# Early read-back in parts of four sequences, and the expert number loaded at the head of PE's step

**Profiler page.** The page is one execution under the profiler, slowest core; times in us unless marked ns, Lnnn a source line. Parts: engine busy times, 40 slices in busy tenths (PEclk is TensorE's granted clock), DMA queues, the critical chain, the costliest instruction groups (busy, mean ns, idle before and its releaser), DMA issues.

```text
span 667.9 us, 18097 instructions
## 1 busy us (share of the span) xinstructions
PE 601.4 (90%) x4896; PEld 500.9 (75%) x4897; DVE 373.7 (56%) x1242; ACT 404.0 (60%) x1209; POOL 339.1 (51%) x404
## 2 busy tenths in 40 slices
PE   3769898999999889999999999999999999996897
PEld 1447677777776467677789899999999989895863
DVE  1535767888888343724144555555555555453396
ACT  2748999999998444443355555555555555453471
POOL 0069910046777767877434444444444444342493
PEclk9657999999898889999999999999999999998999
DMA  8992000011111111231122222222222225449044
GB/s 174 334 259 103 1 3 2 2 33 35 46 49 48 45 38 44 71 78 47 42 77 58 63 64 62 61 63 63 65 63 59 63 60 140 97 112 231 30 128 119
DMA packets 51396, 52.22 MB, mean 78 GB/s; under 512 B 11171, under 2 KB 43324, under 8 KB 50804
## 3 DMA queue, kind: packets, MB, share of 16 engines
q1 hardware_dynamic: 23272, 26.41, 14.9%
q0 software_dynamic: 10496, 16.95, 8.8%
q10 hardware_dynamic: 17559, 8.00, 5.3%
HBM read 32.42 MB, written 21.00 MB: 80 GB/s over the span
## 4 chain that ended last, share of the span: by engine, by line
PE 53%; ACT 18%; POOL 9%; issue 9%; DMA 7%; DVE 1%; SPq 1%; ACTq 0%; POOLq 0%; DVEq 0%
PE ps L802 19%; PE ps L791 17%; ACT w_flat L877 9%; POOL ordered L471 9%; DMA xg<-ordered 5%; PE ps L606 2%; PE ps L782 2%; PE ps L823 2%; PE ps L619 2%; ACT w_flat L885 2%; ACT q_t L909 2%; DMA w_flat<-xT 2%; PE ps L715 1%; ACT o_t L916 1%; PE ps L543 1%
## 5 line engine op out<-in xcount | busy, mean ns | idle before, releaser
L959 ACT ACTIVATE hg_t<-ps,w_flat 128x128 f32<-128x128 f32 x544 | 155.5, 369 | 151.7 <-PE ps L791 151.0
L508 POOL DMA_INDIRECT results<-pad_v,xg x136 | 131.9, 970 | 177.0 <-DVE pad_v L1332 173.6
L802 PE MATMUL ps<-w_all,hg_t 128*128 x1088 | 152.9, 284 | 12.4 <-issue 9.6
L471 POOL DMA_INDIRECT ordered<-store,slot_u x128 | 134.3, 1050 | 39.2 <-issue 34.6
L802 PEld LDWEIGHTS ps<-w_all,hg_t 128*128 128x128 f32 x1088 | 132.3, 192 | 26.3 <-issue 24.8
L791 PE MATMUL ps<-w_flat 128*128 128x128 f32 x1088 | 145.2, 277 | 0.0
L1313 DVE COPY w_flat<-w_all 128x644 f32 x136 | 88.5, 651 | 82.0 <-issue 81.9
L791 PEld LDWEIGHTS ps<-w_flat 128*128 128x128 f32 x1088 | 133.0, 193 | 0.6 <-issue 0.2
L877 ACT ACTIVATE w_flat<-ps,top_s,krec 121x121 f32<-121x121 f32 x256 | 96.1, 487 | 0.8 <-DVE top_s L1157 0.8
L1332 DVE TENSOR_TENSOR pad_v<-ps,w_flat 128x128 f32<-128x128 f32 x136 | 39.7, 292 | 57.1 <-PE ps L802 54.0
L867 ACT ACTIVATE act_t<-ps,cols_sb 128x484 f32<-128x484 f32 x64 | 40.9, 666 | 39.6 <-PE ps L606 34.6
(11 more groups left out here) (176 smaller groups left out, 785.0 us busy)
## 6 DMA issues: line engine op xcount, KB each, us to landing
xg<-ordered ACTq DMA_DIRECT2D x120, 64.5 KB, 1.8
w_all<-results SPq DMA_DIRECT2D x3, 1792.0 KB
w_all<-re_w SPq DMA_DIRECT2D x4, 1024.0 KB, 8.5
w_all<-re_w SPq DMA_DIRECT2D x16, 256.0 KB, 7.3
results<-pad_v,xg POOLq DMA_INDIRECT x136
ordered<-store,slot_u POOLq DMA_INDIRECT x128
w_all<-results SPq DMA_DIRECT2D x8, 224.0 KB
y<-y_all SPq DMA_DIRECT2D x8, 224.0 KB
```

The lines of the kernel that those rows point to most:

```text
L471: pool.indirect_dma_start(ordered, bass.IndirectOffsetOnAxis(ap=slot_u[:, k, b:b + 1], axis=0), x2_rows[:, b, :], None).then_inc(sorted_in ...
L508: pool.indirect_dma_start(results, bass.IndirectOffsetOnAxis(ap=xg_ids[:, t % U, C:C + 1], axis=0), yg[:, t % R, :], None).then_inc(yg_out ...
L802: mm = nc.tensor.matmul(ps[:, 4 + r % 2, 0:C], hg_t[:, r % 4, fb, :], w_all[:, e, at:at + C], start=(fb == 0), stop=(fb == FB - 1))
L959: g = nc.scalar.activation(hg_t[:, q % 4, fb, :], ps[:, 2 + q % 2, fb * TS:(fb + 1) * TS], ACT.Gelu, bias=w_t[:, q % 4, F + fb:F + fb + 1])
```

**Starting point.**

- median of 3 runs: 670.76 us (669.9 to 670.91)
- the profiled execution, its own time: 669.68 us
- its span in the profile: 667.9 us
- PE busy: 601.4 us (90%)
- ACT / DVE / POOL busy: 404.0 / 373.7 / 339.1 us
- mean granted TensorE clock: 0.959
- PE's down matmuls (L802), first to last start: 336.7 to 634.7 us

**Computes.**

```python
gate_probs = softmax(x @ gate_w.T)
top_v, top_i = top_k(gate_probs, 4)          # 16 experts
top_v = softmax(top_v)
combine = einsum('tk,tke->te', top_v, one_hot(top_i, 16))
routed = 0
for e in range(16):                          # 128 -> 512 -> 128
    routed += combine[:, e:e+1] * (gelu(x @ w1[e] + b1[e]) @ w2[e] + b2[e])
shared = mean of two MLPs of the same size, over all tokens
return h + routed + shared
```

**Change tried.** The read of places 0 to 2, one transfer of 16 KB a token position for 112 positions and one for the other 9, becomes eight pairs of transfers of four sequences each, 2 KB a position. The waits on them count to 32 * NCH, NCH being 8. On PE, the load of tile i's expert number moves from behind the wait for its gelu (`up_sb`) to the head of the step.

```diff
@@ sync: reads of places 0 to 2
                 for r in range(R):
                     sp.wait_ge(yg_out[r], count)
-                for lo, hi in halves:
-                    sp.dma_start(back[lo:hi, k, :, :], items_y[lo:hi, k, :, :]).then_inc(early_in[k], 16)
+                for c in range(NCH):
+                    seqs = slice(c * CB, (c + 1) * CB)
+                    for lo, hi in halves:
+                        sp.dma_start(back[lo:hi, k, seqs, :], items_y[lo:hi, k, seqs, :]).then_inc(early_in[k], 16)
@@ gpsimd: weighting of place 2
-                pool.wait_ge(early_in[2], 32)
+                pool.wait_ge(early_in[2], 32 * NCH)
@@ tensor: step of the tile loop
             def slot(i, r):
+                if has(i):
+                    e = pe.value_load(tile_u[0:1, bass.ds(i, 1)], min_val=0, max_val=E - 1)
                 if has(i + 2):
...
                     after(pe, yg_sb, i - 1, NT)
-                    e = pe.value_load(tile_u[0:1, bass.ds(i, 1)], min_val=0, max_val=E - 1)
                     for fb in range(FB):
@@ vector: weighting of places 0 and 1
-                    dve.wait_ge(early_in[k], 32)
+                    dve.wait_ge(early_in[k], 32 * NCH)
```

**Estimate beforehand.** The prediction took a ring through two engines to bound the tile loop. From 670.8 us it took 16 for the moved load and 6 for the reads, giving 648.8, forecast as 649 us, range 634 to 664.

**Outcome.** The kernel now needs 4.2% less time.

The kernel with both edits takes 641.11 us (median of 4 runs, 639.5 to 643.73) against 670.33 us of the kernel before on the same chip (median of 4, 668.2 to 670.91): 0.958 of it, 95% interval 0.955 to 0.961, or 29.2 us less.

The account below looks back on a forecast made before the run.

Parts of the forecast that it names:

- The ring of two steps: In the tile loop, gelu, expert-number load and down matmuls form a ring over two tiles: 4.23 us, 2.12 a tile.
- It no longer follows the gelu: At the step's head the load runs while eight queued down matmuls drain: 2.00 us a step, 16 us less.
- 0.05 us of margin over a floor of 1.95: PE's floor: 1.04 us from down to up, about 0.93 from up to down, 1.95; expected step 2.00.
- PE's queue is deep enough: On PE, a load was already hidden behind eight queued up matmuls in the step of 1.99 us.
- The term for the reads: With 2 KB runs, short rows come between the parts; most of PE's 7.9 us wait for tile loads goes, 6 us.
- The way to a slower end: Load uncovered at the step's head, 0.4 us bare a tile: step 2.35 us, 696 us in all; slower given 0.09.

**Why the prediction was nearly right, and where it missed.**

The prediction was 649 us, 634 to 664, by two terms: 16 us for moving the load of the expert number out of a ring through PE and ACT, and 6 us for shorter runs in the read-back. The change took the kernel from 670.33 to 641.11 us, 29.2 us less, in the range and 8 us below the forecast.

The main cause of the gain, shown by single edits: the register load of the expert number stood behind PE's wait for the gelu, and so inside the ring gelu, load, down matmuls, which set the pace of the tile loop. With the load alone moved the kernel took 656.21 us, 14.9 less; with the reads cut and the load left, 660.20 us, and moving it there was worth 19.1 us. The second cause is the length of the read-back's runs: cut alone it gave 10.9 us, and 15.1 on top of the moved load.

Point by point:

- The ring of two steps was read rightly. The prediction took from the alternation of 2.24 and 1.99 us and from the 0.90 us between gelu and down matmuls that the load is nearly all of the gap. At the last tile of the changed kernel, where nothing hides it, that gap fell from 0.89 to 0.15 us, and a second load in the ring added 0.94 us to two steps.
- "It no longer follows the gelu" is the step that failed, though the 2.00 us a step came out (3.98 for two). PE takes instructions in order, so at the head of a step the load comes behind the down matmuls of the step before, and those waited for their gelu. With the load moved once more, directly ahead of the wait for the gelu and behind the up matmuls, the steps became 1.90 us each and the kernel took 627.04 us, 14.1 less than the change. The prediction's 0.05 us of margin over a floor of 1.95 was luck: the floor is 1.90, and the rest is this longer ring. (Its two parts, 1.04 and 0.93 us, add up to 1.97.) With two loads at the head the kernel took 695.58 us and two steps 4.92 us, as that ring gives, and not the 5.7 that a load bare in each step would.
- That PE's queue is deep enough for one load holds: directly ahead of the wait for the gelu it cost nothing, with PE busy in 50.00 of 50 us.
- The term for the reads was the one mis-sized: 6 us foreseen, 10.9 measured alone. Three things were left out. None of the wait stayed (7.9 us before), since a tile's load landed within 6.7 us, as far as known, and 9.8 us pass from its issue to its transpose. The clock came on top: after a wait of 4.87 us the up matmuls took 1.98 us instead of 1.06, at a mean granted clock of 0.58. And the two terms are not independent, though the 3 to 4 us that speak for it are little more than the scatter. With faster steps the same uncut reads cost more: waits of 9.3 us in place of 7.9, since 9.9 us instead of 10.8 cover a load while the longest landing stayed (18.6 us, before 18.55), and a granted clock of 0.85 in place of 0.91 from 600 to 620 us. So cutting them was then worth 15.1.
- That it is the length of a run, and not the size of a transfer, was assumed and is borne out, but not isolated. Eight transfers a place with runs of 16 KB took 672.48 us with landings of up to 29.7 us, so small transfers alone don't help; but those reads were slower themselves. Two parts of 8 KB a run took 647.24 us, between the two, with the transfers' size in between as well. The Trainium skill says in "DMA: Bandwidth & Descriptors", section "Queues, rings and completion order", that a DMA engine goes round its queues and changes only at the end of a packet. The traces agree as far as they go. The page of the profile counts 592 packets of 8 KB and more for the kernel before (51,396 less 50,804) and 230 for the kernel after (54,464 less 54,234). The difference of 362 fits the 363 runs of 16 KB (three places of 121 positions) as one packet of the profile each; with them gone a tile's load landed in 6.1 us instead of 14.6. In what order an engine took its queues, no run shows.
- The way to a slower end, 0.4 us bare on each tile because the down matmuls are queued late, named the right mechanism with the wrong size: it left 0.1 us a step.

Left open: why eight transfers of 16 positions, 16 KB a run, moved 147 GB/s, some 1.7 us of a DMA engine a run, where one of 112 positions and one of 9 moved 253, some 1.0 us a run, with the DMA engines about as busy; and how much of the tile loads' delay is the length of a run alone.

**What to carry to other kernels.**

A register load on PE took 0.7 to 0.9 us of its instruction stream; put it where nothing in front of it waits for another engine, that is, right ahead of the wait and behind matmuls that are free to run, and look for steps of alternating length, the sign of a ring over two steps. When a bulk transfer runs beside short, needed loads, cut its runs and not only its transfers, and compare the landing time of the loads with the time from their issue to their first use, read from the trace and not counted in steps: the six steps here, 12 us, were 9.8. Expect such a stall to grow when the loop becomes faster.

**What was not expected of the hardware.**

- The same load of one number costs 0.22, 0.1 or 0 us a step, against the fastest place, by its place in the stream: behind the wait 2.12 us a step, at the head 2.00, ahead of the wait 1.90.
- Cutting a read of 16 KB runs by positions, eight transfers instead of two, made it slower: 147 GB/s against 253, and the kernel 16.3 us longer than uncut.
- During the reads of places 1 and 2 the landing of a tile load, 1.8 us otherwise, took 5.4 to 6.7 us beside runs of 2 KB, 6.9 to 12.4 beside 8 KB and 12.6 to 18.6 beside 16 KB, as far as it is known, at a share of the DMA engines of 1.03, 0.95 and 0.99.
